# One decoder layer's rounds put in a new order on four engines, with shorter steps on VectorE

## What was changed

On every engine the stages of a round stand in other units. The value product moves from bank A to bank B. The transposed q and k of a block go into one tile, with 4 instructions of ScalarE instead of 8 for 128 tokens. The filtered values were taken through Abs on ScalarE, then a minimum and a product on VectorE; now VectorE clips them straight from the bank and ScalarE squares them. Odd heads' factor was multiplied into the reciprocals; now even and odd heads are scaled apart, the odd ones with the factor in the same instruction. The ternary rows take two operations instead of three, and the scale 0.5 and a sign sit in the weights. Some tiles lie at other addresses.

```diff
@@ -1756,10 +1757,10 @@
 
     PA, PB = {}, {}
     for b in range(NBLK):
-        for n in ("t1", "qk0", "qk1", "turn0", "turn1", "val"):
+        for n in ("t1", "qk0", "qk1", "turn0", "turn1"):
             PA[n, b] = len(PA)
-    for t in range(NBLK + 3):
-        for n, off in (("wout", 2), ("circ", 1), ("xqt", 3), ("ffn", 3), ("at", 1)):
+    for t in range(-1, NBLK + 3):
+        for n, off in (("at", 2), ("wout", 2), ("circ", 1), ("xqt", 3), ("ffn", 3), ("val", -1)):
             if 0 <= t - off < NBLK:
                 PB[n, t - off] = len(PB)
...
@@ -1926,20 +1927,20 @@
             for u in range(NUNIT):
                 if units(NUNIT * t + u + 3):
                     keys(NUNIT * t + u + 3)
-                if u == 1 and blocks(t - 3):
+                if u == 0 and blocks(t - 3):
+                    power(3, t - 3)
+                if u == 2 and blocks(t - 3):
+                    y_sum(t - 3)
+                if u == 4 and blocks(t - 3):
                     power(4, t - 3)
-                if u == 2 and blocks(t - 2):
+                if u == 5 and blocks(t - 2):
                     power(2, t - 2)
-                if u == 4 and blocks(t - 2):
+                if u == 6 and blocks(t - 2):
                     z_sum(t - 2)
-                if u in (5, 6) and blocks(t - 1):
-                    rms(t - 1, u - 5)
-                if u == 5 and blocks(t - 2):
-                    power(3, t - 2)
-                if u == 6 and blocks(t - 2):
-                    y_sum(t - 2)
-                if u == 7 and blocks(t + 2):
+                if u == 6 and blocks(t + 2):
                     power(1, t + 2)
+                if u in (6, 7) and blocks(t - 1):
+                    rms(t - 1, u - 6)
 
     def tensor_sums(pe):
         def sums(r):
...
@@ -1984,10 +1985,10 @@
             turn(p_a, n1).then_inc(done, 1)
 
         def val(b):
-            done = tenant("a", "val", b)
+            done = tenant("b", "val", b)
             for c in range(TC):
                 for k in range(KC):
-                    mm = nc.tensor.matmul(p_a[:, c * DIM:c * DIM + DIM], xt1[:, k, c * P:c * P + P],
+                    mm = nc.tensor.matmul(p_b[:, c * DIM:c * DIM + DIM], xt1[:, k, c * P:c * P + P],
                                           v_w[:, k, :], start=k == 0, stop=k == KC - 1)
             mm.then_inc(done, 1)
...
@@ -2105,25 +2106,24 @@
                     pv(g - 3)
                 if units(g + 2):
                     score(g + 2)
-                if u == 0 and blocks(t - 2):
+                if u == 0 and blocks(t + 1):
+                    t1(t + 1)
+                if u == 1 and blocks(t - 2):
+                    attn_t(t - 2)
+                if u in (1, 2) and blocks(t + 1):
+                    qk(t + 1, u - 1)
+                if u == 3 and blocks(t - 2):
                     wout(t - 2)
-                if u == 3 and blocks(t - 1):
+                if u in (3, 5) and blocks(t + 1):
+                    turn_qk(t + 1, u // 2 - 1)
+                if u == 4 and blocks(t - 1):
                     mix(t - 1)
-                if u == 4 and blocks(t - 3):
+                if u == 5 and blocks(t - 3):
                     xq_transpose(t - 3)
-                if u == 5 and blocks(t - 3):
+                if u == 6 and blocks(t - 3):
                     ffn(t - 3)
-                if u == 7 and blocks(t - 1):
-                    attn_t(t - 1)
-                if blocks(t + 1):
-                    if u == 0:
-                        t1(t + 1)
-                    if u in (1, 2):
-                        qk(t + 1, u - 1)
-                    if u in (3, 5):
-                        turn_qk(t + 1, u // 2 - 1)
-                    if u == 6:
-                        val(t + 1)
+                if u == 7 and blocks(t + 1):
+                    val(t + 1)
                 if units(g + 1):
                     take_max(g + 1)
...
@@ -2168,39 +2168,39 @@
 
         def val(b):
 
-            act.wait_ge(S["a_done"], PA["val", b] + 1)
+            act.wait_ge(S["b_done"], PB["val", b] + 1)
             wait(act, S["pv_done"], NUNIT * (b - 1))
             act.wait_ge(A["s_set"], A_SET + 6)
-            pm = p_a[:, :].rearrange("p (c h e) -> p c h e", c=TC, e=16)
+            pm = p_b[:, :].rearrange("p (c h e) -> p c h e", c=TC, e=16)
             for s in range(2):
                 for o in range(2):
                     ins = nc.scalar.activation(
                         v_bd[SEQ * o:SEQ * o + SEQ, b % 2, :, s, :, VW * o:VW * o + 2 * D1],
                         pm[SEQ * s:SEQ * s + SEQ, :, :, :], ACT.Copy)
-            ins.then_inc(S["a_read"], 1)
+            ins.then_inc(S["b_read"], 1)
 
         def place_qk(b, c):
 
             act.wait_ge(S["a_done"], PA[f"turn{c}", b] + 1)
             wait(act, S["s_done"], NUNIT * (b - 1))
             wait(act, S["kbd_ready"], NUNIT * (b - 1))
-            for o in range(2):
-                pm = p_a[:, o * DIM:o * DIM + DIM].rearrange("p (m s t) -> p m s t", m=2, t=SEQ)
-                for hf in range(2):
-                    for s in range(2):
-                        rows, to = slice(SEQ * hf, SEQ * hf + SEQ), slice(SEQ * s, SEQ * s + SEQ)
-                        dst = (k_st[to, b % 2, hf:4:2, c, :] if o
-                               else q_bd[to, b % 2, hf:4:2, c, SEQ * s:SEQ * s + SEQ])
-                        ins = nc.scalar.activation(dst, pm[rows, :, s, :], ACT.Copy)
+            pm = p_a[:, :].rearrange("p (o m s t) -> p m o s t", o=2, m=2, t=SEQ)
+            for hf in range(2):
+                for s in range(2):
+                    rows, to = slice(SEQ * hf, SEQ * hf + SEQ), slice(SEQ * s, SEQ * s + SEQ)
+                    ins = nc.scalar.activation(qk_bd[to, b % 2, hf:4:2, c, s:3:2 - s, :],
+                                               pm[rows, :, :, s, :], ACT.Copy)
             ins.then_inc(S["a_read"], 1)
 
         def rms(b):
-            act.wait_ge(S["b_done"], PB["circ", b] + 1)
-            wait(act, S["ss_ready"], b)
-            nc.scalar.activation(sq[:, :], p_b[:, :], ACT.Abs, scale=RMS_SCALE).then_inc(S["abs_done"], 1)
+            act.wait_ge(S["cut_done"], b + 1)
             wait(act, S["b_done"], PB["at", b - 1] + 1 if b else 0)
             nc.scalar.activation(att[:, :, :].rearrange("p a b -> p (a b)"), p_b[:, :], ACT.Copy
                                  ).then_inc(S["b_read"], 1)
+
+        def square(b):
+            act.wait_ge(S["cut_done"], b + 1)
+            nc.scalar.activation(sq[:, :], sq[:, :], ACT.Square, scale=RMS_SCALE).then_inc(S["sq_done"], 1)
 
         def at_copy(b):
             act.wait_ge(S["b_done"], PB["at", b] + 1)
...
@@ -2214,29 +2214,32 @@
             nc.scalar.activation(et[:, g % 2, :], p_e[g % 2][:, :], ACT.Copy
                                  ).then_inc(S[f"e_read{g % 2}"], 1)
 
+        norm1(0)
         for t in range(-1, NBLK + 3):
             for u in range(NUNIT):
                 g = NUNIT * t + u
                 if units(g):
                     exps(g)
+                if u == 0 and blocks(t):
+                    val(t)
+                if u == 1 and blocks(t + 1):
+                    t1(t + 1)
+                if u == 2 and blocks(t - 2):
+                    at_copy(t - 2)
+                if u in (4, 6) and blocks(t + 1):
+                    place_qk(t + 1, u // 2 - 2)
+                if u == 5 and blocks(t - 1):
+                    rms(t - 1)
                 if units(g - 2):
                     copy_exp(g - 2)
-                if u == 0 and blocks(t - 2):
-                    at_copy(t - 2)
-                if u == 0 and blocks(t + 1):
-                    norm1(t + 1)
-                if u == 1 and blocks(t + 1):
-                    t1(t + 1)
-                if u in (4, 6) and blocks(t + 1):
-                    place_qk(t + 1, u // 2 - 2)
-                if u == 7 and blocks(t + 1):
-                    val(t + 1)
-                if u == 3 and blocks(t - 2):
+                if u == 5 and blocks(t - 1):
+                    square(t - 1)
+                if u == 1 and blocks(t - 3):
+                    norm_y(t - 3)
+                if u == 5 and blocks(t - 2):
                     norm_z(t - 2)
-                if u == 4 and blocks(t - 1):
-                    rms(t - 1)
-                if u == 6 and blocks(t - 2):
-                    norm_y(t - 2)
+                if u == 7 and blocks(t + 2):
+                    norm1(t + 2)
 
     def vector_constants(dve):
         chain = Chain(dve, A["time_chain"], 0, 0, 8)
...
@@ -2335,22 +2338,27 @@
             dve.wait_ge(S["pv_done"], 2 * at + 2)
             acc = p_o[m][:, 0:SUB // 2 * VW].rearrange("p (h e) -> p h e", e=VW)
             ch(nc.vector.reciprocal(rin[:, m, :].unsqueeze(2), acc[:, :, 2 * D1:VW]))
-            ch(nc.vector.tensor_scalar(rin[:, m, 1:SUB // 2:2], rin[:, m, 1:SUB // 2:2], neg_lam[:, 0:1],
-                                       None, ALU.mult))
```

(99 more changed lines are left out.)

## The program it belongs to

```python
x = x + _L1_attn_ref(_layernorm(x, axis=-1), ...)
x = x + _L1_xattn_ref(_layernorm(x, axis=-1), ctx_2048, ...)
x = x + _L1_ffn_ref(_layernorm(x, axis=-1), ...)

# _L1_attn_ref: 16 heads, each with two causal softmaxes; D = 8
q = apply_rotary_interleaved((query @ Wq).reshape(bsz, tgt_len, 2 * H, D), cos, sin)
k = apply_rotary_interleaved((query @ Wk).reshape(bsz, tgt_len, 2 * H, D), cos, sin)
attn1 = causal_attn_pair(q1, k1, v1, v2, mask, scale)
attn2 = causal_attn_pair(q2, k2, v1, v2, mask, scale)
attn_freq = jnp.fft.rfft(attn1, axis=1) - lambda_full * jnp.fft.rfft(attn2, axis=1)
attn = jnp.fft.irfft(attn_freq * filt[None, :, None, None], n=tgt_len, axis=1)
attn = attn * jax.lax.rsqrt(jnp.mean(attn * attn, axis=-1, keepdims=True) + EPS) * rms_weight
return (attn * (1.0 - LAMBDA_INIT)).reshape(bsz, tgt_len, H * 2 * D) @ Wout

# _L1_xattn_ref: y = Z + summary, then its normalization with gamma and beta
# _L1_ffn_ref:
x_q = jnp.where(x > 0.33, 0.5, jnp.where(x < -0.33, -0.5, 0.0))
w_rram = ternary_quantize(weight, 0.2, 0.6) + rram_variation
return jnp.einsum('bsd,od->bso', x_q, w_rram)
```

## Baseline

| what | us |
|---|---|
| median of 3 runs | 1314.19 (1312.3 to 1316.95) |
| the profiled execution's own time | 1308.63 |
| its span | 1306.8 |
| PE busy over the span | 1088.6 (83%) |
| DVE busy over the span | 882.2 (68%) |
| ACT busy over the span | 496.1 (38%) |
| POOL busy over the span | 541.8 (41%) |

### One profiled run, no edit

One profiled execution on the slowest core, in us unless ns is written; L12 is line 12 of the kernel. 1 busy time (PEld: TensorE's weight loads), 2 busy tenths in 40 slices (PEclk: granted clock), 3 DMA queues, 4 the chain that ended last, 5 costly groups with the idle time before them and its releaser, 6 DMA issues.

```text
span 1306.8 us, 24340 instructions
## 1 busy us (share of the span) xinstructions
PE 1088.6 (83%) x8212; PEld 921.3 (70%) x8274; DVE 882.2 (68%) x2108; ACT 496.1 (38%) x1191; POOL 541.8 (41%) x585
## 2 busy tenths in 40 slices
PE   6998998899989888976578799999468878888853
PEld 5898898888888888875467698978335655555632
DVE  5757678778777868777875466756235677787753
ACT  5533333343334323322234233333135555455520
POOL 1111222342433434342432266656623466555763
PEclk9999999999999999987689899999769999999965
DMA  5411010101001010105357587766510000000000
GB/s 169 145 34 57 1 42 1 54 18 55 22 30 38 14 63 14 51 14 155 110 168 239 123 176 121 119 103 112 95 48 10 9 25 25 25 10 17 18 25 16
DMA packets 73087, 83.99 MB, mean 64 GB/s; under 512 B 11768, under 2 KB 63064, under 8 KB 72968
## 3 DMA queue, kind: packets, MB, share of 16 engines
q1 hardware_dynamic: 56040, 60.67, 15.6%
q0 software_dynamic: 14592, 19.41, 8.9%
q10 hardware_dynamic: 2336, 2.36, 0.5%
HBM read 49.83 MB, written 32.58 MB: 63 GB/s over the span
## 4 chain that ended last, share of the span: by engine, by line
PE 34%; DVE 26%; DMA 14%; issue 9%; POOL 7%; ACT 7%; SPq 2%; DVEq 0%; POOLq 0%; ACTq 0%
DMA x_sh<-y_sb,xe 4%; PE bank L515 4%; DMA yt<-y_sb,xe 4%; PE bank L517 4%; PE bank L516 4%; DMA xs<-xg,slot 3%; PE bank L576 3%; PE bank L2016 2%; PE bank L1997 2%; DVE at_lo L925 2%; PE bank L552 2%; PE bank L1502 2%; POOL probs L415 1%; PE bank L2071 1%; PE bank L564 1%
## 5 line engine op out<-in xcount | busy, mean ns | idle before, releaser
L742 ACT ACTIVATE qk<-bank,b_col 128x256 f32<-128x256 f32 x256 | 107.1, 470 | 215.2 <-PE bank L517 213.0
L415 POOL TENSOR_TENSOR probs<-shifted,rowinv 64x512 f32<-64x512 f32 x64 | 71.0, 1109 | 271.7 <-DVE rowinv L913 204.3
L515 PE MATMUL bank<-xt_hi,w_hi 128*128 128x256 f32 x512 | 152.7, 298 | 5.3 <-DVE w_lo L877 4.9
L516 PE MATMUL bank<-xt_lo,w_hi 128*128 128x256 f32 x512 | 146.6, 286 | 0.0
L517 PE MATMUL bank<-xt_hi,w_lo 128*128 128x256 f32 x512 | 146.4, 286 | 0.0
L1890 POOL TENSOR_TENSOR k_bd<-k_st,bd_mask 128x512 f32<-128x512 f32 x64 | 67.3, 1055 | 111.1 <-PE bank L2016 70.6
L515 PEld LDWEIGHTS bank<-xt_hi,w_hi 128*128 128x128 f32 x512 | 100.1, 195 | 6.4 <-issue 4.5
L758 ACT ACTIVATE at_hi<-bank,b_col 128x256 fp32r<-128x256 f32 x128 | 53.7, 471 | 133.0 <-PE bank L576 133.0
L1558 ACT ACTIVATE act_e<-bank 128x176 f32<-128x176 f32 x112 | 35.5, 317 | 173.5 <-PE bank L1448 173.5
L516 PEld LDWEIGHTS bank<-xt_lo,w_hi 128*128 128x128 f32 x512 | 100.2, 196 | 0.0
L517 PEld LDWEIGHTS bank<-xt_hi,w_lo 128*128 128x128 f32 x512 | 99.8, 195 | 0.0
(11 more groups left out here) (305 smaller groups left out, 3128.7 us busy)
## 6 DMA issues: line engine op xcount, KB each, us to landing
xe<-xs SPq DMA_DIRECT2D x80, 136.0 KB
e_stage<-w_up SPq DMA_DIRECT2D x18, 352.0 KB
terms<-w_qkv SPq DMA_DIRECT2D x12, 512.0 KB, 4.8
down<-w_down SPq DMA_DIRECT2D x16, 176.0 KB
xs<-zero SPq DMA_DIRECT2D x17, 136.0 KB, 2.3
yt<-zero ACTq DMA_DIRECT2D x1, 2176.0 KB, 8.3
xin<-x SPq DMA_DIRECT2D x8, 256.0 KB, 3.1
terms<-w_o SPq DMA_DIRECT2D x4, 512.0 KB, 4.5
```

The source lines that it names most:

```text
L415: pool.tensor_tensor(probs[r, :, SEQ * s:SEQ * s + SEQ], expd[r, :, :], rowinv[r, :].unsqueeze(2).broadcast_to([SEQ, TC * GH, SEQ]), ALU.m ...
L515: nc.tensor.matmul(out, l_hi, r_hi, start=start, stop=False, skip_group_check=True)
L516: nc.tensor.matmul(out, l_hi, r_lo, start=False, stop=False, skip_group_check=True)
L742: ins = nc.scalar.activation(qk[:, par, hh, o, :], p_proj[hh % 2][:, o * TOK:o * TOK + TOK], ACT.Identity, bias=b_col[:, o, h:h + 1])
```

## On the chip

New time over old: 0.9749, so faster.

| | us |
|---|---|
| kernel before, median | 1315.57 (1312.3 to 1321.43) |
| kernel after, median of 4 | 1281.47 (1278.87 to 1285.12) |
| ratio after to before | 0.9749, 95% interval 0.9711 to 0.9788 |
| profiled execution of after, its span | 1283.84, 1282.0 |

What follows compares the result with a forecast made beforehand. No engine was taken as full; TensorE's bank waits lay on the path. Gains of 12 us in full rounds, 7 in filling rounds and 2 at the start, less 4 at the end, left about 17: 1297 us, range 1283 to 1313.

Steps and rivals of the forecast that it cites:

- the waits of TensorE, not its amount of work, were to be had: Last layer's full rounds: no engine is full, TensorE stands where a bank is unread; about 4.3 us a round.
- The two waits named: Full rounds: ternary rows' transpose waits 2.3 us for ScalarE's copy of att, value product 1.1 us for placing of keys.
- about 3 us in each of four full rounds (12): Last layer's four full rounds: shrunken bank waits gain about 3 us each, 12 us in all.
- The 1.5 us of the transpose's wait: Full rounds: perhaps 1.5 of 2.3 us stay, as the copy of att now waits for VectorE's clipping behind a heavy unit.
- the clock was priced with one pair of score products (0.9 us): Full rounds: behind the transpose's wait the clock falls briefly, a pair of score products taking 1.92 us instead of 1.02.
- VectorE alone would gain some 1.3 us, which is not what ends the round: Full rounds: VectorE's shorter work gains some 1.3 us of 29.85 but does not end the round; bank waits do.
- The merged placing of q and k: Full rounds: half as many ScalarE instructions place q and k; no gain of its own was given.
- the value product's bank matters: Full rounds: the value product, waiting 1.1 us for keys in the shared bank, moves to the other bank; bank waits shrink.
- Seven us for the three rounds that fill: Last layer's three filling rounds: a gain of 2.5 us each, 7 us in all.
- Two us at the start: Last layer's start: 2 us gained, as the first exponentials no longer stand behind the placing of values.
- Four us added at the end: Last block's chain: the norm's statistics now follow the previous block's last product, adding 4 us.
- The rival of 1324 us: Six tenants in one bank, waiting for loaded VectorE, cost 1 us a round; end grows by 5; chance of slower 0.10.

## Review

### Why the prediction was wrong

The main cause of the 34 us: in the last layer's full rounds TensorE stood about half as long for the other engines' lists, and its granted clock stayed at 1.00. A full round fell from 37.75 to 32.57 us; TensorE's waits in it fell from 5.45 to 2.7 us, and its busy time from 32.3 to 30.3 us at an unchanged number of instructions. Some 1.3 us of that busy time go with the granted clock, which rose from 0.95 to 1.00: with the ternary rows one unit later, or with q and k placed by four copies, and all else as before, a round was busy 31.0 us at 1.00. The other 0.7 us are not explained. The four full rounds hold 23.4 of the layer's 31.9 us. Neither half of the change does this by itself: the new order with all old instructions took 1297.15 us (36.5 us a round, in which TensorE waited 2.7 us for VectorE's copy of the ternary rows and the clock was 0.95 again), the new instructions in the old order 1292.58 us (35.1 us a round). The two ratios, 0.9859 and 0.9838, would make 0.9699 if each worked for itself; together they measured 0.9749.

- **That the waits of TensorE, not its amount of work, were to be had: right.** The two waits named, that of the ternary rows' transpose for ScalarE's copy of the filtered values (att) and that of the value product for the placing of keys, are both gone.
- **The term "about 3 us in each of four full rounds (12)": this is the step that failed, by its size.** It measured 5.1 to 5.2 us in three of them and 7.9 in the first, 23.4 in all. The sum took 4.3 us a round as what could be had, two waits of 2.3 and 1.1 us and 0.9 us for the clock, and kept 1.5 us of it. Two parts were too small. The 1.5 us of the transpose's wait were kept because the copy of att was to wait for VectorE's clipping behind a heavy unit. It does wait, 1.3 us a round in the trace of after, but the prediction left out what the copy lost ahead of it: ScalarE no longer places q and k (2.2 us) nor takes Abs in the same unit, so the copy ends 2.7 us behind the filter's product instead of 5.4, and the transpose starts with no idle time ahead of it. And the clock was priced with one pair of score products (0.9 us), while the whole busy time of the round fell by 2.05 us, some 1.3 us of it with the clock. Against this, what the sum left aside came out worse, not better: the waits that it did not name rose from 2.05 to 2.7 us a round, as waits for exponentials and their copies came in place of others.
- **"VectorE alone would gain some 1.3 us, which is not what ends the round": wrong.** VectorE's busy time fell by about that, 29.85 to 28.16 us in one round, but the list is worked off in order, and what stands late in it releases TensorE. In the new order, with q and k placed by eight copies of ScalarE in both, VectorE's forms (Abs on ScalarE with them) decide between 36.5 us a round (old) and 32.6 (new): the squares' two passes stood ahead of VectorE's copy of the ternary rows, for which the next product waits. No one of them does it alone: undone one at a time in the new kernel, the squares cost 2.8 us over the four full rounds, the ternary rows 1.8 and the odd heads' factor 5.4, and all of them with the eight copies 10.6.
- **The merged placing of q and k was left in the sum as part of the bank waits.** In the old order it alone gave 0.75% (1303.35 us): the two named waits fell by 0.7 us each, others grew by more, and what was left of the gain is busy time at a clock of 1.00. In the new order undoing it left the full rounds at 32.6 us. So it was worth something only in the old order, where it stood ahead of a copy that TensorE waited for.
- **That the value product's bank matters: not borne out.** Back in bank A at its new unit, the kernel took 1284.88 us, with the same full rounds of 32.6 us. Whether its new unit matters was not tried by itself.
- **Seven us for the three rounds that fill: right,** 6.5 measured. **Two us at the start,** where the first exponential no longer stands behind the placing of values: right as far as that exponential, which starts 27.1 us after the layer's first addition instead of 29.0; up to the first score product it is 0.8 us, and the first round that fills, already in the 6.5, gained another 0.8. **Four us added at the end:** the mechanism was right, the size was not. In the trace of after the last block's sum ended at 1261.27 us and its statistics began at 1263.05, behind the previous block's last addition, while before they began at once; from the last filter's product to the end it took 48.0 us instead of 46.5. But that product came 19.2 us after the last score product instead of 21.7, so the end as a whole got 1.0 us shorter.
- The rival of 1324 us, a bank with six tenants that costs 1 us a round, did not come: TensorE's waits of after list no bank that VectorE had not read.

What removing the largest wait alone gives is shown by one more run: with the ternary rows' transpose and product alone one unit later, the wait of 2.3 us went and the clock rose to 1.00, and the kernel took 1309.29 us against 1314.98 for the kernel before on the same chip. TensorE then waited 1.8 us for an exponential and 1.6 us for GpSimd's keys, and the round was 37.2 us.

What stays open: why the first full round before took 40.6 us, 2.8 more than the others. TensorE's waits in it come to 7.8 us, 2.4 more than in the next ones, 1.4 us of them for VectorE's normalized att and 1.6 us for GpSimd's keys; with the ternary rows alone one unit later that round took 37.2 us. The cause was not tried by itself; nor was which pairs of the three VectorE forms suffice, nor what makes the 0.7 us of busy time at the same clock.

### What to carry to other kernels

Where several engines work off fixed lists in order, price a change of order by all of TensorE's waits in one steady round, those that go and those that come in their place, plus what its clock loses, not by the largest wait: removing that one alone gave 0.5 of 5.2 us a steady round here, because other waits grew in its place. A shorter instruction on an engine that is not the fullest is worth what stands behind it in its list, so look for the copy or the read that releases another engine, and count what that engine does between its inputs and that copy. And add up the round as busy time plus waits for each variant, beside the granted clock: it tells a gain in waits from one in busy time, and two variants at the same clock tell how much of the busy time the clock is.

### What the runs showed of the hardware

A wait can cost more than its length, but does not always. With the order alone new, TensorE stood 2.76 us, and the twelve matmuls that followed took 2.56 us instead of 1.47; the round's granted clock was 0.95, a mean of stretches at 2.4 GHz and at 1.2. In the kernel before it was 0.95 too, behind a stand of 2.3 us. But one round earlier with the order alone new a stand of the same 2.76 us was followed by 1.47 us and a clock of 1.00, and with the factor undone one round was at 0.95 in which no listed wait was above 0.9 us, so what makes the clock fall is not settled here. The Trainium skill, "TensorE: Matmul & The Clock Gate", section "What's actually happening", says that the array is clocked at one of two rates, 1.2 or 2.4 GHz. The pair of score products, at 1.02 or 1.92 us, agrees with that.

Instructions of VectorE on SBUF stretched beside some of GpSimd's. The factor's product in the kernel before took 0.23 us in one place and 1.06 in another, where it ended 0.02 us after GpSimd's two keys; its mean in the last layer was 0.46 us. Nine of the 32 took 0.95 us or more, and each ended 0.02 or 0.03 us after an instruction of GpSimd on 512 columns (the keys or the norm's scale and shift); beside GpSimd's powers, rows of 2.9 us on 16 columns, it took 0.23. These are two places in the kernel before, the first with GpSimd's row:

```profile
1110.51 2.04 POOL L1890 TENSOR_TENSOR k_bd<-k_st,bd_mask 128x512 f32<-128x512 f32 x2
...
1111.51 1.06 DVE L2338 TENSOR_SCALAR rin<-rin,neg_lam 128x8 f32<-128x8 f32 x1
```

```profile
1122.83 0.23 DVE L2338 TENSOR_SCALAR rin<-rin,neg_lam 128x8 f32<-128x8 f32 x1
```

The instruction that took its place reads the bank and took 0.34 us each of the 32 times, here with their mean in ns:

```profile
L2345 DVE SCALAR_TENSOR_TENSOR osc<-rin,neg_lam,bank 128x128 f32<-128x128 f32 x32 | 10.8, 337 | 0.0
```

The Trainium skill, "SBUF — State Buffer", section "Who interferes with whom", says that VectorE and GpSimd lock a shared pair of ports against each other for a whole instruction, and that a VectorE instruction with at most one SBUF input outside the two-port modes is not concerned. For the most part the trace agrees: the stretched products ended with GpSimd's instructions, and the new one, with the reciprocals in SBUF and the values in the bank, was not stretched; that the product was not stretched beside GpSimd's powers, the rule does not explain. The new ternary rows paid for it too: their second operation, with both inputs in SBUF, took 1.41 us in each of the four full rounds, beside the keys, and 0.69 the other four times.
